# Delta layer and latent attention of a two-layer decoder: the latent attention's weight products issued inside the last delta round, its queries inside its own loop, and another tail for each delta round

### What is the reference?

```python
def _L0_attn_ref(hidden_states, W_qkvz, ..., W_out):
    ...                                   # projection, 4-tap convolution, silu, l2 norms
    o = _chunk_gated_delta_rule(q, k, v, g, beta)
    xg = o * _silu(z)
    xg = xg * rsqrt(mean(xg * xg, -1) + 1e-06) * norm_weight
    return xg.reshape(B, T, -1) @ W_out

def _L0_xattn_ref(hidden_q, kv_c, Wq, w_kc_q, w_kc_kv, W_qr, W_kr, Wo):
    q_hk = (hidden_q @ Wq.T).reshape(b, s, H, K)
    q_big = einsum('bshk,hkq->bshq', q_hk, w_kc_q)
    kv_rope = kv_c * cos[None] + _rotate_half(kv_c) * sin[None]
    q_r = einsum('bshq,hqr->bhsr', q_big, W_qr)
    k_r = einsum('bld,hdr->bhlr', kv_rope, W_kr)
    attn = softmax(einsum('bhsr,bhlr->bhsl', q_r, k_r), axis=-1)
    ctx_c = einsum('bhsl,bld->bhsd', attn, kv_rope)
    ctx_lat = einsum('bhsd,hkd->bshk', ctx_c, w_kc_kv)
    return ctx_lat.reshape(b, s, H * K) @ Wo.T

x = x + _L0_attn_ref(_layernorm(x), ...)
x = x + _L0_xattn_ref(_layernorm(x), ctx_512, ...)
```

### What does the change do?

The weight products of the latent attention become jobs (class LatentFold) that the last delta round issues at the places where earlier rounds have the next round's projections and gates. The keys are rotated on GpSimd in that round, in two halves, and turned there. Their inputs are fetched during the last round into buffers that its weights no longer need. The separate stage is gone; its layer norm opens the latent loop's block. The queries of a quad of heads are made inside the loop's first units, with the folded weights of two heads stacked in one stationary operand of 128 columns (before, a head's 64 columns were put in twice). In the tail of every round the second tile is turned before it is normed, each of the eight heads gets a product of its own, and VectorE scales each by its norm factor while it adds it to the residual.

```diff
+        w_room = Arena(nc, tmp, "dn_w_room", KD * J * QKV)
+        w, wz = w_room.place("dn_w", [P, KD, J, QKV]), hold.place("dn_wz", [P, KD, J, ZW])
...
-    TAIL += [("sr",), ("z", 2), ("z", 3)] + [("xt", 0, h) for h in range(GR)] + [("ss",), ("out", 0), ("out", 1)]
-    TAIL += [("xt", 1, h) for h in range(GR)] + [("out", 2), ("out", 3)]
+    TAIL += [("sr",), ("z", 2), ("z", 3)] + [("xt", 0, h) for h in range(GR)] + [("ss",), ("out", 0)]
+    TAIL += [("xt", 1, h) for h in range(GR)] + [("out", 1)] + [("head", j) for j in range(J)]
...
+    FOLDS = {("p", 0, 0): ("f1", 0), ("p", 0, 1): ("f4", 0), ("p", 1, 0): ("f2", 0), ("p", 1, 1): ("f1", 1)}
+    LEVEL_FOLDS = {1: [("f3", 0), ("f4", 1)], 2: [("f2", 1), ("f1", 2)], 3: [("f3", 1), ("f2", 2)],
+                   4: [("f4", 2), ("f3", 2)], 5: [("f1", 3), ("f4", 3)]}
+    for l in range(1, TOP):
+        FOLDS.update(zip((FILL[l], ("pad", l)), LEVEL_FOLDS[l]))
+    FOLDS.update({("z", 1): ("f2", 3), ("sr",): ("kv", 0), ("z", 2): ("f3", 3), ("z", 3): ("kv", 1)})
...
+                    if last_round(e):
+                        sp.wait_ge(pj.sem, pj.after(e, PJ[-1]))
+                        fold.fetch_low(sp)
+                        sp.wait_ge(vj.sem, vj.after(e, LAST_CONV))
+                        sp.wait_ge(pm.sem, pm.after(e - 1, ("qs", GR - 1)))
+                        fold.fetch_first(sp)
...
+                fold.fetch_rest(sp)
...
+                    def folds(*entries):
+                        for entry in entries:
+                            fold.tensor(pe, FOLDS[entry], take(entry, e, e))
+                    if last_round(e):
+                        folds(*PJ[:2])
+                    else:
                         project(e + 1, PJ[:2])
...
                     def ahead(name):
                         if last_round(e):
+                            if name in FOLDS:
+                                fold.tensor(pe, FOLDS[name], take(name, e, e))
...
+                    def turned(c, src, ready):
                         for h in range(GR):
                             bank = job(("xt", c, h))
-                            pe.wait_ge(gm.sem, gm.after(e, ("xn", c, h)))
+                            pe.wait_ge(gm.sem, gm.after(e, (ready,) + ((c, h) if c == 0 else (h,))))
...
-                        for n in range(2):
-                            bank = job(("out", 2 * c + n))
-                            pe.wait_ge(am.sem, am.after(e, ("xt", c, GR - 1)))
-                            for a in range(2):
-                                for h in range(GR):
-                                    j = 2 * n + a
-                                    last = nc.tensor.matmul(m.bank[:, bank, 0:D], xT[:, 2 * h + c, j, :], wo[:, j, h, :],
-                                                            start=(a == 0 and h == 0), stop=(a == 1 and h == GR - 1))
-                            last.then_inc(pm.sem, 1)
+                    def summed(n):
+                        bank = job(("out", n))
+                        for a in range(2):
+                            for h in range(GR):
+                                j = 2 * n + a
+                                last = nc.tensor.matmul(m.bank[:, bank, 0:D], xT[:, 2 * h, j, :], wo[:, j, h, :],
+                                                        start=(a == 0 and h == 0), stop=(a == 1 and h == GR - 1))
+                        last.then_inc(pm.sem, 1)
...
+                    turned(0, lambda h, j: xn[:, 2 * h, j, :], "xn")
+                    if not last_round(e):
+                        sum_columns(e + 1)
+                    pe.wait_ge(am.sem, am.after(e, ("xt", 0, GR - 1)))
+                    summed(0)
+                    turned(1, lambda h, j: xg[:, h, C * j + 1, :], "xg")
+                    summed(1)
+                    pe.wait_ge(am.sem, am.after(e, ("xt", 1, GR - 1)))
+                    for j in range(J):
+                        bank = job(("head", j))
+                        for h in range(GR):
+                            last = nc.tensor.matmul(m.bank[:, bank, D * h:D * h + D], xT[:, 2 * h + 1, j, :], wo[:, j, h, :],
+                                                    start=True, stop=True)
+                        last.then_inc(pm.sem, 1)
...
+                        if not more and 1 <= l < TOP - 1:
+                            fold.scalar(act, FOLDS[FILL[l]], bank_of(FILL[l]))
+                            fold.scalar(act, FOLDS["pad", l], bank_of(("pad", l)))
...
-                        t.tensor_tensor(xn[:, 2 * h + c], xg[:, h, c::C, :], cols(rx[:, h, c]), ALU.mult).then_inc(gm.sem, 1)
                     for h in range(GR):
-                        rms(0, h)
+                        root(0, h)
+                        pool.wait_ge(gm.sem, gm.after(e, ("rp", 0, h)))
+                        t.tensor_tensor(xn[:, 2 * h], xg[:, h, 0::C, :], cols(rx[:, h, 0]), ALU.mult).then_inc(gm.sem, 1)
...
+                def after_front(e, s):
+                    if last_round(e):
+                        fold.gpsimd(pool)
+                rounds(pool, front, lambda e, s: None, lambda e, s: (after_front(e, s), rest(e, s)), lambda e, s: None)
...
+                    for j in range(J):
+                        dve.wait_ge(pm.sem, pm.after(e, ("head", j)))
+                        for h in range(GR):
+                            dve.wait_ge(gm.sem, gm.after(e, ("rp", 1, GR - 1)))
+                            dve.wait_ge(vm.sem, vm.after(e, before(j, h)) if (j, h) != (0, 0) else vm.after(e - 1, ("xh", J - 1, GR - 1)))
+                            t.scalar_tensor_tensor(out=m.x[:, 1, :], in0=m.bank[:, bank_of(("head", j)), D * h:D * h + D],
+                                                   scalar=rx[:, h, 1, j:j + 1], in1=m.x[:, 1, :], op0=ALU.mult,
+                                                   op1=ALU.add).then_inc(vm.sem, 1)
...
-def latent_attention(nc, m, ctx, tag, d, fetch_later):
-        layer_norm(nc, m, tag, range(C), fetch)
-        with nc.Block() as block:
-            @block.sync
-            def _(sp):
-                fetch_rest(sp)
-            @block.tensor
-            def _(pe):
-                for i in range(PAIRS + 3):
-                    if i < PAIRS:
-                        pe.wait_ge(s_w[i % SLOTS], i // SLOTS * 32 + 32)
-                        if i:
-                            pe.wait_ge(s_e1, i)
...
-                        for h in range(2):
-                            for k in range(KD):
-                                last = nc.tensor.matmul(m.bank[:, 4 + n % 2, SEQ * h:SEQ * h + SEQ],
-                                                        wfold[:, n % 2, k, h].rearrange("p a n -> p (a n)"), m.xnT[:, k, :],
-                                                        start=(k == 0), stop=(k == KD - 1))
-                        last.then_inc(s_q, 1)
...
+class LatentFold:
+    PARTS = 4
+    JOBS = [("f1", 0), ("f4", 0), ("f2", 0), ("f1", 1), ("f3", 0), ("f4", 1), ("f2", 1), ("f1", 2), ("f3", 1), ("f2", 2),
...
+    def tensor(self, pe, job, bank):
+        nc, m, (kind, n) = self.nc, self.m, job
+        heads = [(i, h, 2 * (i % 2) + h) for i in (2 * n, 2 * n + 1) for h in range(2)]
+        if kind == "f1":
+            pe.wait_ge(self.s_low, 16)
+            for i, h, c in heads:
+                wqr, wkr = self.lowpart(i, h, 0, CQ), self.lowpart(i, h, CQ, L)
+                nc.tensor.matmul(m.bank[:, bank, L * c:L * c + L], wqr[:, 0:P], wkr, start=True, stop=True)
+                last = nc.tensor.matmul(m.bank[self.rows(i), bank, 4 * L + L * c:5 * L + L * c], wqr[:, P:CQ], wkr,
+                                        start=True, stop=True)
+        elif kind == "f4":
+            pe.wait_ge(self.s_wide, 16 * n + 16)
+            for i, h, c in heads:
+                last = nc.tensor.matmul(m.bank[L * h:L * h + L, bank, D * (i % 2):D * (i % 2) + D],
+                                        self.widepart(i, h, 0, L), self.widepart(i, h, L, D), start=True, stop=True)
+        elif kind == "f2":
+            pe.wait_ge(self.s_square[n % 2], 16 * (n // 2) + 16)
+            pe.wait_ge(self.s_copied, self.copied(("f1", n)))
+            for i, h, c in heads:
+                nc.tensor.matmul(m.bank[:, bank, L * c:L * c + L], self.squarepart(i, h, 0, KW), self.f1A[:, c, :],
+                                 start=True, stop=False)
+                last = nc.tensor.matmul(m.bank[:, bank, L * c:L * c + L], self.lowpart(i, h, CQ + L, KW),
+                                        self.f1B[self.rows(i), c, :], start=False, stop=True)
+        elif kind == "f3":
+            pe.wait_ge(self.s_copied, self.copied(("f2", n)))
+            for i, h, c in heads:
+                for k in range(KD):
+                    at = 2 * KD * L * (i % 2) + 2 * L * k + L * h
+                    last = nc.tensor.matmul(m.bank[:, bank, at:at + L], self.squarepart(i, h, KW, D)[:, P * k:P * k + P],
+                                            self.f2[:, c, :], start=True, stop=True)
...
```

(121 more changed lines are left out.)

381 lines of the change are left out of this document (173 added, 208 removed).

### What did one profiled run look like?

One profiled execution on the slowest core, in us unless ns is written; L12 is line 12 of the kernel. 1 busy time (PEld: TensorE's weight loads), 2 busy tenths in 40 slices (PEclk: granted clock), 3 DMA queues, 4 the chain that ended last, 5 costly groups with the idle time before them and its releaser, 6 DMA issues. The chain is left out here.

```text
span 845.3 us, 16603 instructions; the slowest of 8 cores (826.1 to 845.3 us)
## 1 busy us (share of the span) xinstructions
PE 725.5 (86%) x6836; PEld 549.4 (65%) x6836; DVE 437.5 (52%) x935; ACT 324.0 (38%) x729; POOL 182.7 (22%) x190
## 2 busy tenths in 40 slices
PE   2788887898798997777598978999999998878998
PEld 2667776778687786667466754556665795544776
DVE  1768793977577782755110346666666224233111
ACT  2923633345224523142111126666656313342222
POOL 1031033400631043304100003333333101221111
PEclk9989999999988887788756699999999997667999
DMA  6230200202020001000295740000000097000610
GB/s 194 94 108 2 102 1 1 103 3 102 1 102 3 3 1 44 8 3 1 59 244 155 230 153 1 1 1 1 1 1 2 2 316 303 1 0 1 232 49 6
DMA packets 11178, 55.71 MB, mean 66 GB/s; under 512 B 2592, under 2 KB 4256, under 8 KB 7008
## 3 DMA queue, kind: packets, MB, share of 16 engines
q1 hardware_dynamic: 10960, 54.39, 19.8%
q10 hardware_dynamic: 144, 0.26, 0.1%
HBM read 54.46 MB, written 0.13 MB: 65 GB/s over the span
## 5 line engine op out<-in xcount | busy, mean ns | idle before, releaser
L1101 DVE SCALAR_TENSOR_TENSOR dn_ct<-dn_raw,dn_cw,dn_ct 128x256 f32<-128x256 f32 x192 | 88.4, 527 | 1.9 <-ACT dn_ct L941 1.7
L1552 POOL TENSOR_SCALAR mla_prob<-mla_prob,mla_rec 128x1601 f32<-128x1601 f32 x32 | 51.4, 1607 | 108.9 <-DVE mla_rec L1620 108.9
L688 PE MATMUL bank<-xnT,dn_w 128*128 128x256 f32 x256 | 68.3, 423 | 2.3 <-DVE dn_AT L1139 1.1
L1598 DVE TENSOR_REDUCE mla_nh<-bank 128x1 f32<-128x800 f32 x64 | 60.4, 986 | 11.9 <-PE bank L1488 11.7
L688 PEld LDWEIGHTS bank<-xnT,dn_w 128*128 128x128 f32 x256 | 52.5, 212 | 12.0 <-issue 2.5
L1488 PE MATMUL bank<-mla_rot,mla_q 64*128 64x400 f32 (+1 forms) x256 | 55.4, 538 | 3.9 <-ACT mla_prob L1576 2.6
L1519 PE MATMUL bank<-mla_PT,mla_kv 128*64 128x256 f32 (+1 forms) x416 | 51.1, 386 | 2.0 <-ACT mla_cT L1564 2.0
L882 PE MATMUL bank<-dn_wo,dn_xT 128*128 128x256 f32 x128 | 37.0, 454 | 17.8 <-ACT dn_xT L1028 17.8
L1576 ACT ACTIVATE mla_prob<-bank,mla_nm 128x800 f32<-128x800 f32 x32 | 29.7, 929 | 55.8 <-DVE mla_nm L1601 55.8
L930 ACT ACTIVATE dn_raw<-bank 128x512 f32<-128x512 f32 x32 | 18.7, 595 | 83.7 <-PE bank L688 67.8
L1069 POOL TENSOR_TENSOR dn_R<-dn_vp,dn_ks 128x512 f32<-128x512 f32 x8 | 10.0, 1272 | 174.6 <-DVE dn_ks L1201 174.6
(11 more groups left out here) (267 smaller groups left out, 1448.2 us busy)
## 6 DMA issues: line engine op xcount, KB each, us to landing
moe_ring<-in_m_w SPq DMA_DIRECT2D x16, 1152.0 KB, 16.0
dn_w<-in_dn_w SPq DMA_DIRECT2D x4, 2048.0 KB, 9.4
mla_tall<-in_mla_tall SPq DMA_DIRECT2D x8, 704.0 KB, 8.5
dn_wz<-in_dn_wz SPq DMA_DIRECT2D x4, 1024.0 KB, 8.2
dn_wo<-in_dn_wo SPq DMA_DIRECT2D x4, 1024.0 KB, 5.8
mla_low<-in_mla_low SPq DMA_DIRECT2D x8, 192.0 KB, 6.6
ffn_gate<-in_f_gate SPq DMA_DIRECT2D x1, 1024.0 KB, 8.4
ffn_up<-in_f_up SPq DMA_DIRECT2D x1, 1024.0 KB, 11.6
```

What stands on the lines that cost most here:

```text
L688: last = nc.tensor.matmul(m.bank[:, bank, SEQ * a:SEQ * a + SEQ], w[:, k, 2 * hf + a, HW * ch:HW * ch + HW], m.xnT[:, k, :], start=(k == 0 ...
L1101: t.scalar_tensor_tensor(out=ct[s][:, ch, j], in0=raw[:, ch, j, i:i + SEQ], scalar=cw[s][:, j, ch, i:i + 1], in1=ct[s][:, ch, j], op0=ALU. ...
L1552: self.nc.gpsimd.tensor_scalar(self.prob[:, u % 2, :], self.prob[:, u % 2, :], self.rec[:, u % 2:u % 2 + 1], 1.0, ALU.mult, ALU.mult).then ...
L1598: nc.vector.tensor_reduce(self.nh[:, u % 2, half:half + 1], m.bank[:, 2 * half:2 * half + 2, 0:width], mybir.AxisListType.XY, ALU.max, neg ...
```

### What were the times without the change?

| | us |
|---|---|
| median of 3 timed runs | 841.51 (839.98 to 880.33) |
| profiled execution, its own time | 847.12 |
| span of its slowest core, core 0 | 845.3 |
| spans of all cores | 826.1 to 845.3 |
| PE busy | 725.5 (86% of the span) |
| DVE, ACT, POOL busy | 437.5, 324.0, 182.7 |
| last work of the delta rounds (DVE, residual sum) ends at | 414.68 |
| first score product of the latent loop starts at | 500.15 |
| stretch 200 to 350 us: PE busy, granted clock | 130.90 of 150, 0.84 |
| stretch 500 to 650 us: PE busy, granted clock | 139.52 of 150, 1.00 |
| stretch 650 to 845 us: PE busy, granted clock | 174.57 of 195, 0.88 |

### What happened to the run time?

The edit saved 3.9% of the run time.

The changed kernel takes 809.16 us (median of 4 runs, 805.18 to 815.43); the ratio to the kernel before is 0.9613, with a 95% interval of 0.9565 to 0.9662. So it is some 32 us faster than the 841.51 us of before; 51.5 were forecast. The times in the table are read from VectorE's residual sums and from the first and last score product of each core.

What follows compares the result with a forecast made beforehand. The prediction took TensorE to bound the kernel where the change acts. Its terms, -75 + 25 + 3 - 6 = -53, led from 841.5 to 788.5 us; with 2 us for clock it predicted 790 us, range 768 to 812.

Steps and rivals of the forecast that it cites:

- The stage removed: Between the last delta round and the first score product: 85.5 us go, except 10 for layer norm and first queries; minus 75.
- The weight products in the last round: Last delta round: about 41 us of fold products at clock 0.80, about 16 of it hidden; plus 25 us.
- I expect no large new waits: Last delta round: copies on little-busy ScalarE and fetches started a round ahead should cause no large new waits.
- Idle time in the round hides 16 us: Last delta round: PE idle 9.5 us in 50, so about 16 in 85 could hide weight products.
- The clock: Last delta round: the moved weight products run at the 0.80 granted to the delta rounds, taking about 41 us.
- The 2 us added for clock lost later: After the rounds: TensorE has no slow stretch left before the loop, so 2 us added for clock lost later.
- The queries: First loop units: half the instructions, some 10 us of PE instead of 21, beside softmax waits; plus 3 us.
- The new tail: End of every delta round: second tile's norm leaves the path; minus 3 us in the last, minus 1 in each before; minus 6.
- Slower if the low clock goes on through the loop: Loop and behind: 0.80 instead of 1.00 and 0.88 adds some 80 us, about 870 us; chance 0.03 for slower by over 2%.

### Why the prediction held, at the upper end of its range, and was 19 us too fast

The forecast was 790 us, within 768 to 812; the kernel takes 809.2, against 841.5 before. The main cause of the gain is that a stage of its own of 80.6 us, the weight products and queries between the delta rounds and the attention loop, is gone but for 10.9 us, while its products lengthen the last delta round by less than that. Half of the gain is the move itself: with the same products in a block of their own behind the round the kernel takes 824.9 us. The other half is already there in that kernel, whose stage takes 70.2 instead of 80.6 us and whose rounds are shorter; which part of the new stage made the 10 us, no run separates. The main cause of the missing 19 us is that the last round grew by 37 us, from 78.3 to 115.2, where 22 were forecast (25 for the products less 3 for the tail), and at least 14 us of the growth are an order of copies on ScalarE and not the products.

TensorE's time in the last round, in us. These are means of the cores, so that the columns add up, and lie within 1 us of the medians in the text. A product counts up to the start of the next one; the turns of the keys count with the weight products.

| last delta round | length | weight products | round's own products | idle | granted clock |
|---|---|---|---|---|---|
| before | 78.6 | 0 | 60.6 | 18.0 | 0.84 |
| the change | 115.1 | 40.0 | 60.2 | 15.0 | 0.80 |
| the change, copies of the results moved ahead | 100.3 | 36.5 | 56.7 | 7.1 | 0.87 |
| weight products in a block of their own behind the round | 73.8 | 0 | 56.9 | 16.9 | 0.90 |

- **The stage removed, minus 75 us.** Measured minus 69.7. The 10 us for layer norm and first queries were right (10.9). The 85.5 us of the stage were read on one core, which was among the three longest; the median of the cores is 80.6.
- **The weight products in the last round, plus 25 us.** This term was 41 us of products less 16 us that idle time would hide. The 41 were right (40.0). The 16 were wrong, by the sentence "I expect no large new waits". ScalarE works in program order, and the change put the copies of the products' results behind copies that wait for TensorE's transposes. ScalarE sat idle up to 12.04 us, then did all copies, and TensorE waited up to 2.33 us at one level of the triangular inverse for a bank. With the copies alone moved ahead, the kernel took 791.7 us (ratio 0.9422, against 0.9613), and the last round 101.0 us. A round without any weight products takes 73.7 us, so the products then add 27.3 us, near the 25 forecast; as the change has them they add 41.5. That nearness is in part luck: 36.5 us of products less 10 us hidden, where the forecast had 41 less 16. Low use of ScalarE (18.6 us busy of 78.3 in that round before) said nothing about whether it stood at the right instruction.
- **Idle time in the round hides 16 us.** There was that much: 16.9 us in a round without the products. But as built it hid only 2, since new waits replaced the old ones and 15.0 us stayed idle. With the copies ahead 7.1 us stay idle, so 10 are hidden. (The 16 were scaled to a round of 85 us; the round of that core took 79.9, which gives 15.)
- **The clock.** The products were priced at the 0.80 read in one stretch of the last round, and the round ran at 0.80. But the clock followed what stood in the round: 0.90 without the products, 0.80 with them, 0.87 with the copies ahead. From the first to the second the round's own products went from 56.9 to 60.2 us, which the forecast had at nothing; from the second to the third all products together went from 100.1 to 93.2 us. Why the clock moved is not shown. The 2 us added for clock lost later did not come: from the last score product to the end the kernel takes 191.4 us against 192.4.
- **The queries, plus 3 us in the loop.** Measured plus 3.4 (155.2 to 158.6 us). With their products issued twice the kernel took 4.8 us more, for 7.4 us of added products, so the softmax hides about a third of such work.
- **The new tail, minus 6 us.** The size holds: with the old tail put back the kernel takes 814.8 us, ratio 0.9685 against 0.9613, though the intervals overlap. The place was wrong. All of it lies in the rounds before the last: the third round ends at 321.9 to 323.9 us in the six kernels measured with the new tail and at 329.9 us with the old one put back (in the kernel before at 328.4 us, but at 324.7 on cores 4 to 7 alone). In the last round of the changed kernel the old tail is no slower (113.7 us against 115.2). A round without the weight products and with the new tail took 73.7 us, where the round before took 78.3 with the old one; 3.7 us of that are busy time at another clock, and no run shows that the tail is their cause.
- **Slower if the low clock goes on through the loop.** It did not: the time from the loop's first score product to the next layer's first product was 174.8 us against 171.4. The 80 us set for this case were too many: 139.5 us busy at 1.00 and 174.6 us busy at 0.88 would grow by 52 us at 0.80.

### What carries over to other kernels?

When work moves into gaps of another stage, write down the order on every engine that it touches, not on the busiest alone: a copy that can run early must stand ahead of one that waits, or a lightly used engine becomes the wait. Price the places by running the stage without the work and with it: here the idle time looked like 16 us, and 2 or 10 of it were used, by the order of two or three short copies a level. A term read from one core should be read from the median of the cores as well.

### What did the runs show of the hardware?

A block of short dense products stayed at half clock for as long as it lasted. With the weight products in a block of their own, TensorE was busy in the whole of five consecutive stretches of 10 us, and its granted clock was 0.50 (1.2 GHz) in each, with 0.83 and 1.00 in the 20 us ahead of it, in which it was busy 5.7 and 7.6 us of 10. All eight cores had 0.50 or 0.51 from the end of the last round to the first score product. The kernel before, whose stage mixes the queries' products in, had 0.50 to 0.76 there. Placed between the levels of the triangular inverse in the last delta round, the same products ran in a round with 0.80 (copies of their results behind others) or 0.87 (copies ahead). The Trainium skill (TensorE: Matmul & The Clock Gate, "What's actually happening") has it that "the default state is throttled, and activity releases the throttle". By busy time alone these 50 us do not agree; the measurement decides here. So moving these products among others gained twice: from the gaps (2 or 10 us of idle time used) and from the clock (58 us busy in the block, 40.0 or 36.5 us in the round).

A thinner stream was not granted a higher clock either. With three quarters of the products left out the last round had 0.82 instead of 0.87 (copies ahead) and 0.79 instead of 0.80 (copies behind), and 0.90 with all of them out. What orders these values is not shown.
